# Expert results scaled in their slot and added by the scatter to two sums in DRAM

## The edit

The rows in `x_rows` carry, beside the target token of each expert, the gate of each expert (272 words become 288). GpSimd's goal copy takes both. The copy of a result out of PSUM multiplies by the gate and so waits for the goal. The scatter adds to one of two arrays of sums (`y_sums`), even slots to one, odd slots to the other, and waits for the scatter of two slots before, since that one writes to the same array. Four DMAs clear the sums ahead. The last sums load two rows for a token and add them without a gate (16 operations of 128x512). `weigh`, which makes the gates, stands before `locate`, and the count of a token's choices is no longer made.

```diff
-ROW = H + E
+ROW = H + 2 * E
+ACC = 2
-            back = arena[:, 0:NB * K * H].rearrange("p (c k h) -> p c k h", c=NB, k=K)
+            back = arena[:, 0:NB * ACC * 2 * H].rearrange("p (c a h) -> p c a h", c=NB, a=ACC)
+            def zero_sums(sp, of, a):
+                sp.dma_start(y_sums[of][a].rearrange("(i p) h -> p i h", p=P),
+                             pad[:, 0:H].bitcast(f32).unsqueeze(1).broadcast_to([P, NT + 1, H])).then_inc(sem("sums_zeroed"), 16)
                 def load_back(i):
-                    src = y_rows[m].rearrange("(k t p) h -> t p k h", k=K, p=P)[i]
-                    sp.dma_start(back[:, i % NB], src).then_inc(y_back[i % NB], 16)
+                    for a in range(ACC):
+                        sp.dma_start(back[:, i, a].rearrange("p (t h) -> p t h", t=2),
+                                     y_sums[m][a][2 * i * P:(2 * i + 2) * P, :].rearrange("(t p) h -> p t h", p=P))\
+                          .then_inc(y_back[i], 16)
                     for j in range(E):
                         load_weights(j)
+                        if j in (NS + 2, NS + 5):
+                            zero_sums(sp, 0, (j - NS - 2) // 3)
+                    if m == 0 and n in (50, 60):
+                        zero_sums(sp, 1, (n - 50) // 10)
                 if m == 1:
-                    for i in range(NT):
-                        if i >= NB:
-                            sp.wait_ge(ev("summed"), ((i - NB) // 2 + 1) * K * 2)
-                        load_back(i)
-                        if i >= NB and i % 2 == 1:
-                            store_out((i - NB) // 2)
-                    for j in range((NT - NB) // 2, NT // 2):
+                    for j in range(NT // 2):
+                        load_back(j)
+                    for j in range(NT // 2):
                         store_out(j)
-                    pool.indirect_dma_start(y_rows[m], bass.IndirectOffsetOnAxis(ap=goal[:, n % NG, :], axis=0),
-                                            y[:, n % NY, :], None, bounds_check=K * T - 1, oob_is_err=False).then_inc(y_stored[n % NY], 16)
+                    if t == 0:
+                        pool.wait_ge(sem("sums_zeroed"), (m + 1) * 16 * ACC)
+                    if t >= ACC:
+                        pool.wait_ge(y_stored[(n - ACC) % NY], (n - ACC) // NY * 16 + 16)
+                    pool.indirect_dma_start(y_sums[m][t % ACC], bass.IndirectOffsetOnAxis(ap=goal[:, n % NG, 0:1], axis=0),
+                                            y[:, n % NY, :], None, compute_op=ALU.add).then_inc(y_stored[n % NY], 16)
 # y_out on ScalarE; VectorE's has the same wait and tensor_scalar with ALU.mult
-                    act.activation(y[:, n % NY, :], bank[6 + n % 2][:, 0:H], ACT.Copy).then_inc(each("y_act"), 1)
+                    act.wait_ge(each("goal"), n + 1)
+                    act.activation(y[:, n % NY, :], bank[6 + n % 2][:, 0:H], ACT.Copy,
+                                   scale=goal[:, n % NG, 1:2].bitcast(f32)).then_inc(each("y_act"), 1)
 # in mark: nth is not made any more
-                    dve.scalar_tensor_tensor(row[:, c:c + TPB, H:].bitcast(i32), nth[:, :, :], float(T),
-                                             tok[:, some].unsqueeze(2).broadcast_to([P, TPB, E]),
-                                             ALU.mult, ALU.add)
+                    dve.tensor_copy(cells(c)[:, :, :, 0].bitcast(i32), tok[:, some].unsqueeze(2).broadcast_to([P, TPB, E]))
 # in weigh
-                    step(dve.tensor_tensor(gate[:, some, :], ex[:, some, :],
-                                           total[:, some].unsqueeze(2).broadcast_to([P, TPB, K]), ALU.mult))
+                    dve.tensor_tensor(cells(g * TPB % NR)[:, :, :, 1].bitcast(f32), dense[:, some, :],
+                                      total[:, some].unsqueeze(2).broadcast_to([P, TPB, E]), ALU.mult)
                 def combine(j):
...
+                    two = X[:, 2 * j:2 * j + 2, :].rearrange("p t h -> p (t h)")
+                    for a in range(ACC):
+                        if a == 0:
+                            dve.wait_ge(y_back[j], back_in_layer_1[j] + 16 * ACC)
+                            dve.wait_ge(each("residual"), m * NT + 2 * j + 2)
+                        else:
+                            dve.wait_ge(ev("summed"), j * ACC + a)
+                        dve.tensor_tensor(two, two, back[:, j, a], ALU.add).then_inc(ev("summed"), 1)
```

More of the change, by code:

```diff
@@ L100, in build @@
         x_rows = [nc.dram_tensor(f"x_rows{m}", ((E + 1) * REGION, ROW), u32, kind="Internal").ap() for m in range(2)]
-        y_rows = [nc.dram_tensor(f"y_rows{m}", (K * T, H), f32, kind="Internal").ap() for m in range(2)]
+        y_sums = [[nc.dram_tensor(f"y_sums{m}_{a}", (T + P, H), f32, kind="Internal").ap() for a in range(ACC)]
+                  for m in range(2)]
         X = keep("X", [P, NT, H])
@@ L124, in build @@
         pad = keep("pad", [P, ROW], u32)
-        gates = [keep(f"gate{m}", [P, NT, K]) for m in range(2)]
         grows = [keep(f"grow{m}", [P, NT]) for m in range(2)]
@@ L201, in moe @@
                     "make": 40}
-            scatter_at = [9 + j for j in range(TPB * K)]
-            gate, grow, drop = gates[m], grows[m], drops[m]
+            scatter_at = [7 + j for j in range(TPB * K)]
+            grow, drop = grows[m], drops[m]
             stats = tile("stats", [P, NT, 6])
@@ L217, in moe @@
             row16 = row[:, :, 0:H].bitcast(f16)
-            logits = tile("logits", [P, NT, E])
-            top = tile("top", [P, NT, 8])
-            topi = tile("topi", [P, NT, 8], u32)
+            logits = tile("logits", [P, TPB, E])
+            top = tile("top", [P, TPB, 8])
+            topi = tile("topi", [P, TPB, 8], u32)
             topf = tile("topf", [P, TPB, K])
@@ L470, in gpsimd @@
                                   allow_small_or_imprecise_dtypes=True).then_inc(made, 1)
-                    pool.wait_ge(made, 7)
+                    pool.wait_ge(made, 6)
                     pool.affine_select(ident[:, :], ident[:, :], [[-1, P]], ALU.not_equal, 1.0, 0, 1)\
@@ L507, in goals_of @@
                         pool.wait_ge(y_stored[(n - NG) % NY], (n - NG) // NY * 16 + 16)
-                    pool.tensor_copy(goal[:, n % NG, :], whole_of[c][:, H:][:, bass.ds(e, 1)]).then_inc(each("goal"), 1)
+                    pool.tensor_copy(goal[:, n % NG:n % NG + 1, :],
+                                     whole_of[c][:, H:].rearrange("p (e two) -> p e two", two=2)[:, bass.ds(e, 1), :])\
+                        .then_inc(each("goal"), 1)
                 if m == 0:
@@ L950, in choose @@
                         dve.wait_ge(route("logits"), i + 1)
-                        dve.max(top[:, i, :], logits[:, i, :]).then_inc(route("top"), 1)
+                        dve.max(top[:, i % TPB, :], logits[:, i % TPB, :]).then_inc(route("top"), 1)
                     for i in range(g * TPB, (g + 1) * TPB):
                         dve.wait_ge(route("top"), i + 1)
-                        dve.max_index(topi[:, i, :], top[:, i, :], logits[:, i, :]).then_inc(route("topi"), 1)
-                    dve.tensor_tensor(dense[:, some, :], logits[:, some, :], top[:, some, 0:1].broadcast_to([P, TPB, E]),
+                        dve.max_index(topi[:, i % TPB, :], top[:, i % TPB, :], logits[:, i % TPB, :]).then_inc(route("topi"), 1)
+                    dve.tensor_tensor(dense[:, some, :], logits[:, :, :], top[:, :, 0:1].broadcast_to([P, TPB, E]),
                                       ALU.subtract)
-                    dve.tensor_tensor(ex[:, some, :], top[:, some, 0:K], top[:, some, 0:1].broadcast_to([P, TPB, K]),
+                    dve.tensor_tensor(ex[:, some, :], top[:, :, 0:K], top[:, :, 0:1].broadcast_to([P, TPB, K]),
                                       ALU.subtract).then_inc(route("to_exp"), 1)
                     dve.wait_ge(route("topi"), g * TPB + TPB)
-                    step(dve.tensor_copy(topf[:, :, :], topi[:, some, 0:K]))
+                    step(dve.tensor_copy(topf[:, :, :], topi[:, :, 0:K]))
                     step(dve.tensor_tensor(chosen[:, :, :, :],
@@ L964, in choose @@
                                            ALU.is_equal))
[L965 to L970, removed]
+                    with nc.allow_low_precision("zeros and ones"):
+                        dve.tensor_reduce(mask16[:, some, :], chosen[:, :, :, :].rearrange("p t k e -> p t e k"),
+                                          AX.X, ALU.add).then_inc(route("mask"), 1)
                     for i in range(g * TPB, (g + 1) * TPB):
@@ L992, in locate, with cells @@
                     step(dve.tensor_tensor(base[:, g + 1, :], base[:, g, :], bank[5][:, g * E:(g + 1) * E], ALU.add))
+                def cells(c):
+                    return row[:, c:c + TPB, H:].rearrange("p t (e two) -> p t e two", two=2)
                 def weigh(g):
@@ L1024, in late_logits @@
                         i = LAST_ROUTED * TPB + 2 * pair + t
```

(66 more changed lines are left out.)

50 lines of the change are left out of this document (20 added, 30 removed).

## The computation

```python
def _L0_ffn_ref(x, norm_w, gate_w, gate_b, w1, b1, w2, b2):
    t = xf * jax.lax.rsqrt(jnp.mean(xf * xf, axis=-1, keepdims=True) + EPS) * norm_w
    logits = t @ gate_w.T + gate_b
    vals, idx = jax.lax.top_k(logits, TOP_K)                 # TOP_K = 4 of 16
    gates_k = jax.nn.softmax(vals, axis=-1)
    G = jnp.zeros((M, E), x.dtype).at[jnp.arange(M)[:, None], idx].set(gates_k)
    h = jnp.einsum('mh,eoh->emo', t, w1) + b1[:, None, :]
    a = jnp.minimum(h[..., ::2], LIMIT)
    b = jnp.clip(h[..., 1::2], -LIMIT, LIMIT)
    act = a * jax.nn.sigmoid(ALPHA * a) * (b + 1.0)
    y = jnp.einsum('emi,edi->emd', act, w2) + b2[:, None, :]
    delta = jnp.einsum('me,emd->md', G, y)
    return x + delta.reshape(B, S, H)
...
x = x + 0.5 * _L0_ffn_ref(_layernorm(x, axis=-1), ...)
x = x + _L0_attn_ref(_layernorm(x, axis=-1), ...)
x = x + 0.5 * _L0_ffn_ref(_layernorm(x, axis=-1), ...)
```

## Where the time went without the edit

| | before |
|---|---|
| median of 3 runs | 870.1 us |
| the profiled execution | 865.67 us, span 863.9 us |
| TensorE busy | 660.8 us (76%) |
| VectorE busy | 645.7 us (75%) |
| ScalarE busy | 489.3 us (57%) |
| GpSimd busy | 368.2 us (43%) |
| scatters of result rows, 158 (L526) | 164.5 us, 1041 ns each |
| chain that ended last: PE / DVE / issue / DMA / POOL | 47 / 19 / 12 / 7 / 4% |

### One profiled run, no edit

How to read it: one execution, slowest core, us unless ns; L and a number is a source line. 1 busy time by engine, 2 the same in 40 slices (tenths; PEclk the granted TensorE clock), 3 DMA queues, 4 the chain that set the end, 5 groups by cost and what they waited for, 6 DMA issues and landing times.

```text
span 863.9 us, 22245 instructions
## 1 busy us (share of the span) xinstructions
PE 660.8 (76%) x5316; PEld 383.9 (44%) x5316; DVE 645.7 (75%) x2163; ACT 489.3 (57%) x999; POOL 368.2 (43%) x517
## 2 busy tenths in 40 slices
PE   2212799899999717777888988887798989999910
PEld 2211466556666503223343344243565656666600
DVE  5899588768887664788788668846598867777757
ACT  2537377767777524257646545543367877777600
POOL 2676547855555504201201123341735864455510
PEclk9999999999999957889999999897899999999965
DMA  9966946865646263722220233452933654444168
GB/s 292 359 214 225 369 165 210 272 202 153 166 109 152 60 206 109 231 70 89 77 56 21 61 105 123 149 164 101 375 108 117 218 161 122 111 110 110 42 194 292
DMA packets 120914, 139.73 MB, mean 162 GB/s; under 512 B 46236, under 2 KB 102549, under 8 KB 120664
## 3 DMA queue, kind: packets, MB, share of 16 engines
q1 hardware_dynamic: 107064, 103.67, 39.4%
q0 software_dynamic: 13728, 34.64, 11.4%
HBM read 72.64 MB, written 63.46 MB: 158 GB/s over the span
## 4 chain that ended last, share of the span: by engine, by line
PE 47%; DVE 19%; issue 12%; DMA 7%; ACT 6%; POOL 4%; SPq 2%; POOLq 1%; DVEq 0%; ACTq 0%
PE banks L647 15%; PE banks L667 8%; PE banks L1703 3%; ACT w2s L1904 3%; PE banks L1679 3%; PE banks L1745 3%; PE banks L656 3%; PE banks L1633 2%; POOL x_rows L498 2%; PE banks L1656 2%; DVE X L1156 2%; DVE pbh L2063 2%; DMA arena<-y_rows 2%; PE banks L578 1%; POOL y_rows L526 1%
## 5 line engine op out<-in xcount | busy, mean ns | idle before, releaser
L526 POOL DMA_INDIRECT y_rows<-y,goal x158 | 164.5, 1041 | 161.4 <-DVE y L1120 60.8
L647 PE MATMUL banks<-w1s,rT 128*128 x684 | 170.5, 386 | 1.1 <-DVE w2s L896 1.1
L1904 ACT ACTIVATE w2s<-banks 128x1024 f32<-128x1024 f32 (+3 forms) x128 | 89.9, 702 | 97.0 <-PE banks L1687 95.1
L2063 DVE CUSTOM_DVE_ANT_0 pbh<-banks,maskq 128x128 bf16<-128x128 f32 (+3 forms) x256 | 113.2, 487 | 42.1 <-PE banks L1656 34.7
L667 PE MATMUL banks<-w2s,hsT 128*128 x948 | 129.8, 273 | 10.0 <-DVE hsT L1113 9.5
L1091 DVE TENSOR_SCALAR pbh<-banks 128x256 f32<-128x256 f32 x158 | 67.0, 424 | 80.4 <-ACT pbh L759 72.9
L784 ACT ACTIVATE banks<-arena 128x512 f32 x142 | 85.4, 601 | 44.0 <-DVE pbh L1091 37.2
L498 POOL DMA_INDIRECT x_rows<-row,row_to x80 | 85.8, 1073 | 42.3 <-DVE row_to L989 22.4
L667 PEld LDWEIGHTS banks<-w2s,hsT 128*128 128x128 f16 x948 | 83.8, 97 | 34.3 <-issue 22.4
L647 PEld LDWEIGHTS banks<-w1s,rT 128*128 128x128 f16 x684 | 63.6, 99 | 59.9 <-issue 6.3
L759 ACT ACTIVATE pbh<-banks 128x256 f32<-128x256 f32 x158 | 60.1, 381 | 38.0 <-PE banks L647 36.4
(11 more groups left out here) (292 smaller groups left out, 1154.1 us busy)
## 6 DMA issues: line engine op xcount, KB each, us to landing
row<-x_rows SPq DMA_DIRECT2D x81, 136.0 KB
arena<-in_w SPq DMA_DIRECT2D x16, 512.0 KB, 6.8
w1s<-y_rows SPq DMA_DIRECT2D x16, 512.0 KB, 4.9
arena<-y_rows SPq DMA_DIRECT2D x16, 512.0 KB, 8.0
arena<-b_rows SPq DMA_DIRECT2D x10, 768.0 KB, 8.0
qk_split<-w1s SPq DMA_DIRECT2D x48, 128.0 KB
arena<-qk_split SPq DMA_DIRECT2D x64, 96.0 KB, 2.3
w_lent<-w1s SPq DMA_DIRECT2D x10, 512.0 KB
```

Source lines behind the costliest of these rows:

```text
L526: pool.indirect_dma_start(y_rows[m], bass.IndirectOffsetOnAxis(ap=goal[:, n % NG, :], axis=0), y[:, n % NY, :], None, bounds_check=K * T - ...
L647: mm = pe.matmul(o, left[:, 2 * r + k, :], w1s[:, bass.ds(e, 1), k, w, :], start=False, stop=(k == HC - 1 and w == 1), skip_group_check=True)
L1904: act.activation(probs[j][:, 2 * pl:2 * pl + 2, :], banks[:, 2:4, 0:SEQ - j * P], ACT.Exp, scale=0.25).then_inc(s("exp"), 1)
L2063: dve.tensor_tensor_reduce(junk[:, (n * U + j) % 3, 0:W], query_bank[(n * U + j) % 3][:, 0:W], maskq[:, SEQ - W:], 1.0, -3e38, ALU.add, AL ...
```

## Timing with the edit

Run time went up by 4.8%.

The changed kernel takes 912.09 us (median of 4 runs, 906.36 to 913.36), the kernel before on the same chip 869.91 us. The ratio is 1.0476, with a 95% interval of 1.0444 to 1.0508: slower by 42 us.

The account below looks back on a forecast made before the run. TensorE was taken to bound the slots, with GpSimd's scatters following, and transfers and sums the tail; 870 less 20 (tail 12, attention's start 5, VectorE's sums 3) plus 5 of costs gave 855 us, range 842 to 900.

Parts of the forecast that it names:

- 20 us saved by fewer loads and sums: Tail 12 us saved; where attention begins, wait and sums about 5 less, VectorE's sums between the scores perhaps 3 less.
- 5 us paid: Closer, later-landing last scatters give back 2 to 3 us; clears, wider rows and earlier gates another 2 to 3.
- the slots untouched: In the slots, TensorE bound at 4.59 us a pair; a scatter's 2.9 us leaves room for the addition.
- 0.5 to 1.5 us later: Scatter landing in the slots: reading and writing instead of writing should cost 0.5 to 1.5 us.
- 1.7 us of room for a pair of slots: Slots: landing 2.06 us plus 0.8 us before start is 2.9 of 4.59 us; addition may add 1.7.
- The strongest way to the other side: Slots: adding scatter lands after 4.5 us, pair 5.3 us, 55 us over 79 pairs, about 910 us; slower overall 0.32.
- The saving after the last slot: Tail after the last landing: 4.2 MB loaded instead of 8.4, 22 to 24 us instead of 35.3, 12 saved.
- Later landings and later last scatters: End of the slots: last scatters come closer together and land later, giving back 2 to 3 us.
- The saving of 8 us around attention: Attention's start: 7.93 us wait and 2.87 us sums shrink by about 5; VectorE's sums between scores perhaps 3 more.
- The small costs: Clearing the sums (9 MB), wider rows and gates made ahead of the row numbers: 2 to 3 us.

## Review

### Why the prediction was wrong

The forecast was 855 us: 20 us saved by fewer loads and sums, 5 us paid, and the slots untouched. The kernel takes 912.1 us. **The main cause is the addition in the scatter: with plain scatters, all else as changed, the kernel took 861.0 us; adding costs 51 us.** It splits in two: 28.5 us that it costs without the wait for the scatter of two slots before, and 25 us of that wait, of which plain scatters pay 2.5 us too.

- **GpSimd's time for an adding scatter: most of 28.5 us. This step was missing.** The forecast priced the addition only as a later landing and took GpSimd's part as it was. But an adding scatter holds GpSimd longer: to the end of the goal copy behind it 1.77 us, against 1.16 us in the same kernel with plain scatters. With the wait taken away (results added into four arrays in turn) the kernel still took 887.1 us, against 858.5 us for the same with plain scatters. Plain scatters with five small copies on GpSimd behind each took 885.3 us, with no added traffic in DRAM: GpSimd's time alone can make a loss of this size. The loss falls in the first 35 slots of each mixture, where GpSimd also scatters token rows; there a round (a row scatter, a result scatter, a goal copy) went from 2.64 to 3.22 us, and before the change GpSimd already waited for no other engine in it. The forecast looked at a stretch without row scatters, where a pair of slots took 4.59 us and GpSimd had room to spare. The whole 28.5 us are not shown to be this: beside the row scatters the five copies lengthened a round by 0.84 us and the addition by 0.61 us. By that measure GpSimd's time is worth some 19 to 21 us of the 28.5, an estimate (26.7 us of the copies, times 0.61 over 0.84, or times 18.1 over 22.7, the us that the addition and the copies put on the 32 rounds together). The rest stays open: the later landing, which frees the result buffers later, the threefold packets, or TensorE's granted clock.
- **The wait for the scatter of two slots before: 25 us. Its size was taken too small.** The forecast let the addition make the landing 0.5 to 1.5 us later, with 1.7 us of room for a pair of slots, and put the cost in the slots at nothing. The room was taken from a landing 2.06 us after the start, that of the last scatter before the change; with plain scatters in the changed kernel it was 2.40 us at the end and 2.4 to 3.8 us on the chain of waits in the slots, which leaves 1.4 us or less. Adding, the last scatter landed 3.84 us after its start, 1.4 us later and so inside the forecast's 0.5 to 1.5; with the 0.75 us before the next one starts, that alone fills the 4.59 us of a pair. On the chain of waits in the second mixture it was 3.7 to 5.6 us, so that some pairs took 5.2 to 5.7 us. Taking the wait away brought 912.1 to 887.1 us. With plain scatters the same wait costs 2.5 us between the medians, within the spread. Why an adding scatter lands later in some slots than at the quiet end was not tried; most of the loss, 16 us, falls in the second part of the first mixture, where the DMA engines were busy for 0.88 of the time, more than in any other part of the slots.
- **The strongest way to the other side was named as a landing after 4.5 us, 55 us and a time of 910 us.** The time came so, but about half of it by what the addition costs without the wait, which that way did not have: that its number fits is in part luck.
- **The saving after the last slot held.** 22 to 24 us were forecast from the last landing to the end, in place of 35.3; it took 22.8. Later landings and later last scatters were forecast to give back 2 to 3 us; from the start of the last scatter the tail fell by 10.7 us.
- **The saving of 8 us around attention was not seen as such.** From the last scatter of the first mixture to the first of the second the time went from 329.7 to 326.8 us in the changed kernel, and to 319.4 us with plain scatters and no wait. But TensorE's matmuls in that stretch took 258.1 us before, 258.0 us in the changed kernel and 248.5 us with plain scatters, at a mean granted clock of 0.89, 0.88 and 0.91. So 9.6 of the plain kernel's 10.3 us stand in the matmuls, and not in the loads and sums that the forecast named. VectorE's wait for the loads of the first sums was 4.1 us before, 8.3 us in the changed kernel and 4.5 us with plain scatters: it did not shrink.
- **The small costs were taken too small.** 2 to 3 us were forecast for clears, wider rows and earlier gates. With plain scatters and no wait the slots still take 12 us more than before (8.3 us in the first mixture, 3.7 us in the second, from the first scatter to the last), so that this kernel wins 10 us and not 20. Clearing the second mixture's sums elsewhere moved nothing (911.3 us), nor did starting the late row scatters two slots later (857.5 against 858.5 us). Which of the rest it is stays open: the wider rows, the gates before the row numbers, the multiplying copies out of PSUM, or the result rows of a slot that belong to no token. The kernel before dropped these rows at the scatter and the changed one sends them to spare rows; with the wider rows that took the software queue from 34.64 to 39.60 MB.

The Trainium skill (DMA: Bandwidth & Descriptors, the section SWDGE vs HWDGE vs iDMA) says that software on a GpSimd core computes the descriptors of every DMA that GpSimd issues, while those issued from SyncE have them made by hardware. The traces fit this, though no run shows how the descriptors are made: for the same 39.60 MB the software queue moved 28896 packets when adding and 13728 when writing, 96 more for each of the 158 scatters, and GpSimd was held 0.6 us longer. The same page of the Trainium skill (Rules for kernel authors) asks that an accumulating DMA wait for an earlier one to the same bytes; that is the wait of this change, and its 25 us went once the scatters went to four arrays, where the reuse of the result buffers orders them. What comes of leaving the wait out no run here shows.

### What to carry to other kernels

Adding in an indirect scatter is paid twice: on GpSimd, which issues it, and in the landing, for which the next scatter to the same rows must wait. Before moving a sum into a scatter, look for the stretch in which GpSimd is fullest, not the typical one, and expect the landing of an adding scatter to vary: here 3.84 us at the quiet end, up to 5.6 us in the slots. Work that leaves an engine (here 30 us of VectorE's) is worth only the part that stood on the path, and the issuing engine must have room for what replaces it.

### What the runs showed of the hardware

- A scatter of 128 rows of 1 KB held GpSimd for 0.97 us when writing and 1.55 us when adding (medians, in the changed kernel with plain and with adding scatters); the packets went from 48 to 144 for each.
- From start to landing the last scatter took 2.06 us in the kernel before, 2.40 us in the changed kernel with plain scatters and 3.84 us when adding. In the slots of the second mixture it was up to 5.6 us when adding (793.18 us of the changed kernel's chain).
- The Trainium skill (DMA: Bandwidth & Descriptors, the section Anatomy of one DMA) puts the fixed part of a DMA from GpSimd at about 2.0 us. The plain scatters' 2.06 and 2.40 us from start to landing, 128 KB of data included, are near that; the adding one's 3.84 us are 1.4 us above the plain one of the same kernel.
- A short GpSimd instruction behind an adding scatter is shown 0.98 us after the scatter's start and with 0.77 us in place of 0.19: its record overlaps the scatter's. Read the end of the pair, not the sum of their times.
- SyncE issued the loads of the sums 0.45 to 0.93 us apart, 8.9 us from the first of sixteen (256 KB each) to the last (888.53 to 897.39), longer than the 6.71 us that the last took to land.
